# Low parts of nine weights on GpSimd, and another order of slots on three engines, in a two-layer Perceiver kernel

### Which function is being tuned?

```python
x = x + L0_xattn(layernorm(x), ctx_512, ...)   # "x0": causal cross-attention, 16 heads of 32
x = x + L0_attn(layernorm(x), ...)             # "a0": attention with a triangular solve
x = x + L0_ffn(layernorm(x), ...)              # "f0": gated SiLU, weights rounded to fp8
x = x + L1_xattn(layernorm(x), ctx_512, ...)   # "x1": as x0, other weights
x = x + L1_attn(layernorm(x), ...)             # "a1": causal attention with ALiBi
x = x + L1_ffn(layernorm(x), ...)              # "f1": weight replaced by its sign times mean |w|

# a0, for each head:
q, k = rope(q, k)
L = softmax(k @ k.T * scale, strictly below the diagonal) * beta
u = solve_triangular(L + I, v)                 # lower
o = softmax(q @ k.T * scale, causal) @ u
```

### Which lines change?

- GpSimd, not VectorE, subtracts the low parts of the nine weights in `SPLIT_BY_POOL`; a weight's preparation there stands behind the statistics of a tile (x1o: ahead of them). VectorE keeps the others.
- In `slot`, VectorE takes the next rows (`take_a`) before the statistics, which come last; ScalarE takes them before it places the probabilities, and normalises last.
- In the slots of a0, ScalarE rounds the first quarter of the next slot earlier and takes q later; VectorE does all quarters before solve step 3.
- In the last tile of a0, TensorE computes the q-k scores first, VectorE and ScalarE make the probabilities between the solve steps, the first gate and up products are spread over the solve, and the attention product writes the bank `B_KK` in place of `B_O`.
- A semaphore `q_copied` says that qT has been copied.

```diff
 KV_IN_F0 = 5
+SPLIT_BY_POOL = {1: "a0q", 2: "a0k", 3: "a0v", 4: "a0o", 24: "x1o", 25: "a1q", 26: "a1k", 27: "a1v", 28: "a1o"}
+SPLIT_ORDER = [name for name, how, _ in UNITS if how == SPLIT and name != "x0q"]
...
         rope_terms_ready, rotated = sem("rope_terms_ready"), sem("rotated")
-        q_T, k_T, bd_cleared = sem("q_T"), sem("k_T"), sem("bd_cleared")
+        q_T, q_copied, k_T, bd_cleared = sem("q_T"), sem("q_copied"), sem("k_T"), sem("bd_cleared")
         q_mm, k_mm, v_mm, beta_mm = sem("q_mm"), sem("k_mm"), sem("v_mm"), sem("beta_mm")
...
+
+        def o_bank(g):
+
+            return B_KK if last_solve(g) else B_O
...
+            def split_weight(name):
+
+                hi, lo = (slot_mem(n) for n in UNITS[UNIT[name]][2])
+                pool.wait_ge(w_hi, SPLIT_ORDER.index(name) + 1)
+                pool.wait_ge(w_ready, UNIT[name])
+                nc.gpsimd.tensor_tensor(lo, raw[:, UNIT[name] % 2, :], hi.bitcast(F32), ALU.subtract).then_inc(w_ready, 1)
+
...
                 b = i % 2
-                if g - 2 in A0[1:]:
+                if g - 2 in A0:
                     add_rope_terms(g - 2)
+                if SPLIT_BY_POOL.get(g - 3) == "x1o":
+                    split_weight("x1o")
                 pool.wait_ge(stats_ready, i + 1)
...
                                         ALU.mult, ALU.mult).then_inc(rstd_ready, 1)
+                if g - 3 in SPLIT_BY_POOL and SPLIT_BY_POOL[g - 3] != "x1o":
+                    split_weight(SPLIT_BY_POOL[g - 3])
                 if g == ALPHA_AT + 3:
...
                     add_out_bias(LN_ORDER[i - 1])
-                if g - 2 == A0[0]:
-                    add_rope_terms(g - 2)
                 for n in range(2, 2 * TILES):
...
                         act.wait_ge(y_mm, a)
-                    nc.scalar.activation(o_hi[:], ps[:, B_O, :].rearrange("p (k t) -> p k t", k=KT),
+                    nc.scalar.activation(o_hi[:], ps[:, o_bank(g), :].rearrange("p (k t) -> p k t", k=KT),
                                          ACT.Copy).then_inc(o_hi_ready, 1)
...
                     act.wait_ge(score_mm, attn_index(g))
-                    nc.scalar.activation(qT[:], ps[:, B_Q, :], ACT.Copy)
+                    nc.scalar.activation(qT[:], ps[:, B_Q, :], ACT.Copy).then_inc(q_copied, 1)
...
                 quant_quarter(*BESIDE_SOLVE[quarter_at(g, 1)])
-                next_lk(g, 1)
-                next_lk(g, 2)
-                quant_quarter(*BESIDE_SOLVE[quarter_at(g, 2)])
                 if last_solve(g):
+                    exponentials(g)
+                    next_lk(g, 1)
+                    quant_quarter(*BESIDE_SOLVE[quarter_at(g, 2)])
+                    place_p(g)
+                    next_lk(g, 2)
                     normalise(g + 3)
-                    exponentials(g)
-                    place_p(g)
                     nc.scalar.activation(silu_table[:], neg_half[:], ACT.Silu)
                     return
-                take_q(g + 1)
+                next_lk(g, 1)
+                quant_quarter(*BESIDE_SOLVE[quarter_at(g, 2)])
+                next_lk(g, 2)
+                quant_quarter(*BESIDE_SOLVE[quarter_at(g + 1, 0)])
                 take_k(g + 1)
...
                 take_a(g + 2)
+                take_q(g + 1)
                 normalise(g + 3)
-                quant_quarter(*BESIDE_SOLVE[quarter_at(g + 1, 0)])
                 place_p(g)
...
                     exponentials(g)
-                if is_attn(g) and normalised_here(g) and g < F1_STATS:
-                    normalise(g + 3)
                 if g != SIGN_AT:
...
                     take_v(g + 1)
+                take_a(g + 2)
                 place_p(g)
-                take_a(g + 2)
                 take_q(g + 1)
...
                     take_v(g + 1)
-                if normalised_here(g) and (not is_attn(g) or g >= F1_STATS):
+                if normalised_here(g):
                     normalise(g + 3)
...
             steps = [0]
-            splits = [0]
             ctx_tiles = [0]
...
                     slots_free(dve, name)
+                    dve.wait_ge(w_ready, j)
                 last = nc.vector.scalar_tensor_tensor(
...
                 if how == SPLIT:
-                    splits[0] += 1
-                    dve.wait_ge(w_hi, splits[0])
+                    dve.wait_ge(w_hi, SPLIT_ORDER.index(name) + 1)
+                    dve.wait_ge(w_ready, j)
                     if name.endswith("kv"):
...
                     dve.wait_ge(o_hi_ready, attn_index(g) + 1)
-                    nc.vector.tensor_tensor(o_lo[:], ps[:, B_O, :].rearrange("p (k t) -> p k t", k=KT),
+                    nc.vector.tensor_tensor(o_lo[:], ps[:, o_bank(g), :].rearrange("p (k t) -> p k t", k=KT),
                                             o_hi[:].bitcast(F32), ALU.subtract).then_inc(o_lo_ready, 1)
...
                 make_l(g)
+                if last_solve(g):
+                    quarter_beside_solve(g, 0)
+                    solve_step(g, 0)
+                    split_o(g - 1)
+                    causal_shift(g)
+                    solve_step(g, 1)
+                    quarter_beside_solve(g, 1)
+                    probabilities(g)
+                    solve_step(g, 2)
+                    stats_next(g)
+                    residual(g - 1)
+                    solve_step(g, 3)
+                    quarter_beside_solve(g, 2)
+                    solve_step(g, 4)
+                    split_o(g)
+                    return
                 quarter_beside_solve(g, 0)
...
                 take_rest(g + 1)
+                quarter_beside_solve(g, 1)
                 solve_step(g, 2)
-                quarter_beside_solve(g, 1)
+                quarter_beside_solve(g, 2)
                 stats_next(g)
...
                 causal_shift(g)
-                if last_solve(g):
-                    solve_step(g, 4)
-                    probabilities(g)
-                    residual(g - 1)
-                    quarter_beside_solve(g, 2)
-                    split_o(g)
-                    return
-                quarter_beside_solve(g, 2)
                 solve_step(g, 4)
...
                 residual(g - 2)
-                stats_next(g)
                 if is_attn(g):
...
                     probabilities(g)
-                for f in f1_at(g, F1_STATS):
-                    ln_stats(f)
                 if g == 3 * TILES:
...
                     take_rest(g + 1)
-                for name in PREPARE_AT.get(g, ()):
-                    prepare(name)
+                if g == SIGN_AT:
+                    prepare("sign")
                 take_a(g + 2)
+                stats_next(g)
+                for f in f1_at(g, F1_STATS):
+                    ln_stats(f)
                 for f in f1_at(g, F1_SIGN):
...
                     pe.wait_ge(qk_ready, a)
+                if g - 1 in A0:
+                    pe.wait_ge(q_copied, a0_index(g))
                 if a == 2 * TILES:
...
                 pe.wait_ge(v_ready, attn_index(g) + 1)
+                pe.wait_ge(q_copied, a0_index(g) + 1)
                 head_scores(B_V, qT, range(KT)).then_inc(score_mm, 1)
...
                     values = LU[:, h, 0:S] if kind(g) == "a0" else v_sb[:, g % 2, S * h:S * (h + 1)]
-                    last = nc.tensor.matmul(ps[S * r:S * (r + 1), B_O, P * m:P * (m + 1)], values, p_bd[:, h, :],
+                    last = nc.tensor.matmul(ps[S * r:S * (r + 1), o_bank(g), P * m:P * (m + 1)], values, p_bd[:, h, :],
                                             start=True, stop=True)
...
                     score_kk(g)
-                if last_solve(g):
-                    ln_transpose(g + 2)
                 issue(q)
-                if last_solve(g):
-                    gate_up(0, 0)
                 attend(g - 1)
-                if last_solve(g):
-                    gate_up(0, 1)
                 issue(k, 8 if g == A0[0] else 4)
...
                 qk_transpose(g + 1)
-                if transposed_here(g) and not last_solve(g):
+                if transposed_here(g):
                     ln_transpose(g + 2)
...
                 last_solve_step(g)
-                if not last_solve(g):
-                    issue(v, 5)
-                    score_kk(g + 1)
-                    issue(v)
+                issue(v, 5)
+                score_kk(g + 1)
+                issue(v)
+
+            def last_a0_slot(g):
+                y = out_project(g - 1)
+                ln_transpose(g + 2)
+                score_qk(g)
+                attend(g - 1)
+                gate_up(0, 0)
+                gate_up(0, 1)
+                solve_step(g, 0)
+                issue(y, 4)
+                solve_step(g, 1)
+                issue(y, 4)
+                solve_step(g, 2)
+                issue(y)
+                solve_step(g, 3)
+                gate_up(0, 2)
+                last_solve_step(g)
+                gate_up(0, 3)
+                attend(g)
...
                 if n == 0:
```

(14 more changed lines are left out.)

### What did one profiled run look like?

One profiled execution on the slowest core, in us unless ns is written; L12 is line 12 of the kernel. 1 busy time (PEld: TensorE's weight loads), 2 busy tenths in 40 slices (PEclk: granted clock), 3 DMA queues, 4 the chain that ended last, 5 costly groups with the idle time before them and its releaser, 6 DMA issues.

```text
span 729.4 us, 27702 instructions
## 1 busy us (share of the span) xinstructions
PE 672.4 (92%) x12388; PEld 554.9 (76%) x12388; DVE 552.6 (76%) x1031; ACT 361.2 (50%) x632; POOL 114.9 (16%) x202
## 2 busy tenths in 40 slices
PE   8899999989999999888799999998999899999986
PEld 7677777777787877766689999997777687877864
DVE  5799876778878888676495454457999897887767
ACT  4567554636636556363493533344656434334332
POOL 5211121110110110100001010111120411321113
PEclk9799999999999999989899999999999999999999
DMA  8423100002200011010131030021230000000001
GB/s 278 142 89 99 60 1 8 7 4 62 62 3 4 7 58 61 4 60 4 59 105 41 1 116 1 1 76 40 91 124 4 2 1 3 3 2 16 17 30 58
DMA packets 16629, 32.91 MB, mean 45 GB/s; under 512 B 2048, under 2 KB 2176, under 8 KB 16512
## 3 DMA queue, kind: packets, MB, share of 16 engines
q1 hardware_dynamic: 15856, 29.95, 12.2%
q0 software_dynamic: 512, 1.05, 0.7%
q10 hardware_dynamic: 144, 0.15, 0.1%
HBM read 29.05 MB, written 2.10 MB: 43 GB/s over the span
## 4 chain that ended last, share of the span: by engine, by line
PE 62%; DVE 15%; ACT 13%; issue 8%; POOL 1%; DMA 0%; ACTq 0%; DVEq 0%; POOLq 0%
PE ps L1593 12%; PE ps L1441 9%; PE ps L1225 8%; PE ps L1227 8%; PE ps L1229 8%; PE ps L1607 6%; ACT p_bd L597 5%; PE ps L1481 2%; PE ps L1392 2%; PE ps L1257 2%; PE ps L1371 2%; ACT wt L539 2%; DVE sc L874 2%; DVE stats L852 2%; PE ps L1359 1%
## 5 line engine op out<-in xcount | busy, mean ns | idle before, releaser
L1225 PE MATMUL ps<-wt,a_hi 128*128 128x512 f32 x252 | 105.3, 418 | 8.0 <-issue 8.0
L1227 PE MATMUL ps<-wt,a_hi 128*128 128x512 f32 x252 | 101.9, 404 | 0.0
L1229 PE MATMUL ps<-wt,a_lo 128*128 128x512 f32 x252 | 101.6, 403 | 0.0
L597 ACT ACTIVATE p_bd<-sc 32x512 f32<-32x512 f32 x128 | 80.3, 628 | 36.7 <-DVE sc L1021 35.5
L1441 PEld LDWEIGHTS ps<-solve 32*32 32x32 f32 (+2 forms) x5120 | 65.0, 105 | 24.9 <-issue 19.1
L1441 PE MATMUL ps<-solve 32*32 32x64 f32 (+3 forms) x5120 | 72.5, 207 | 11.6 <-issue 9.2
L1593 PE MATMUL ps<-a_hi,wt 128*128 128x256 f32 x320 | 79.3, 288 | 3.0 <-issue 2.7
L485 POOL TENSOR_SCALAR norm<-mean_var 128x1 f32<-128x1 f32 x48 | 11.7, 243 | 434.9 <-DVE mean_var L853 434.6
L1593 PE MATMUL ps<-a_lo,wt 128*128 128x256 f32 x320 | 78.6, 283 | 0.0
L1225 PEld LDWEIGHTS ps<-wt,a_hi 128*128 128x128 f32 x252 | 48.0, 190 | 23.1 <-issue 13.3
L1593 PEld LDWEIGHTS ps<-a_hi,wt 128*128 128x128 f32 x320 | 61.0, 191 | 4.3 <-issue 3.7
(11 more groups left out here) (136 smaller groups left out, 1480.4 us busy)
## 6 DMA issues: line engine op xcount, KB each, us to landing
raw<-gate_w SPq DMA_DIRECT2D x3, 1024.0 KB, 5.1
raw<-up_w SPq DMA_DIRECT2D x3, 1024.0 KB, 5.3
raw<-down_w SPq DMA_DIRECT2D x3, 1024.0 KB, 5.4
raw<-a_wqkv SPq DMA_DIRECT2D x3, 1024.0 KB, 5.1
raw<-x_wo SPq DMA_DIRECT2D x2, 1024.0 KB, 6.2
raw<-a_wo SPq DMA_DIRECT2D x2, 1024.0 KB, 5.3
out<-xres SPq DMA_DIRECT2D x8, 256.0 KB, 2.0
xres<-x SPq DMA_DIRECT2D x1, 1280.0 KB, 9.8
```

The lines of the kernel that those rows point to most:

```text
L597: last = nc.scalar.activation(p_bd[rows, :, rows], heads(pT)[rows, :, :], ACT.Copy)
L1225: nc.tensor.matmul(dst, hi(k), w_hi_of(k), start=(k == 0), stop=False)
L1227: nc.tensor.matmul(dst, hi(k), w_lo_of(k), start=False, stop=False)
L1229: last = nc.tensor.matmul(dst, lo(k), w_hi_of(k), start=False, stop=(k == nk - 1))
```

### How fast was the old version?

| | before |
|---|---|
| median of 3 runs | 732.7 us (724.52 to 734.22) |
| profiled execution, time / span | 731.2 / 729.4 us |
| granted clock of TensorE, mean | 0.977 |
| TensorE matmuls busy | 672.4 us (92%) |
| TensorE weight loads busy | 554.9 us (76%) |
| VectorE busy | 552.6 us (76%) |
| ScalarE busy | 361.2 us (50%) |
| GpSimd busy | 114.9 us (16%) |
| chain that ended last | TensorE 62%, VectorE 15%, ScalarE 13%, issue 8% |

### Did it help?

Change in run time: +3.9%.

The change makes the kernel slower: 755.25 us against 729.81 us (medians of four runs each), a ratio of 1.0389 with a 95% interval of 1.0339 to 1.044 (this ratio, like those further on, is the one on record and need not be the quotient of the medians, here 1.035). In the profiled executions the span grows from 729.4 to 754.2 us.

What follows compares the result with a forecast made beforehand. TensorE was taken to bound the kernel, but not everywhere; savings of 3 + 4 + 2 + 2 + 4.5 = 15.5 us gave a forecast of 717 us, between 706 and 730 us.

Steps and rivals of the forecast that it cites:

- GpSimd's 5.2 us: Cross-attention weight slots: estimated low-part subtraction on GpSimd, mostly beside other work; moving it gains about 0.4 us per weight, 3 us.
- the sum: Whole kernel: predicted savings of 3 + 4 + 2 + 2 + 4.5 = 15.5 us, so 717 us.
- the ring of ScalarE and VectorE: Both cross-attention stages: transposed rows taken earlier and statistics last loosen it, 4 us in the second, 2 us in the first.
- the quarters moved ahead in the solve stage: Solve stage, TensorE busy 201.3 of 214 us: two weight quarters ahead of the last steps free perhaps 2 us.
- hiding the last tile's probabilities: Last solve tile, 347 to 353.5 us: scores first hides nearly all the TensorE idle time, 4 to 5 us.
- The other side: Nine slots stretch 2 us each, last tile gives only 4.5 us: about 746 us; slower by over 2% had 0.06.
- two score shifts: First cross-attention stage: their times, 66.59 and 77.67 us, gave 11.08 us for a slot where a weight is prepared.

### Why was the prediction wrong?

717 us was forecast, with a range of 706 to 730 us; it came to 755.25 us.

The main cause of the loss is where GpSimd's 4.6 us subtraction stands in the slot (the time in which every engine does its part for one tile) once the statistics come last. It closes a ring: statistics, GpSimd's subtraction, the issue of the next context load, its landing 5.6 us later, the taking of the next rows, statistics. That ring lasts 13.82 us in a slot that was 11.08 us. The same subtraction keeps VectorE's subtraction of the row maximum open for 4.0 us. This second cost stands ready when the first is taken away: with the context load issued ahead of the subtraction the hold was 5.3 us and the slot still 13.4 us. Neither half of the change costs this alone: the new order with VectorE subtracting took 731.0 us (ratio 1.0009, 0.9975 to 1.0043), the old order with GpSimd subtracting 736.1 us (1.0067), both together 755.25 us (1.0389).

Point by point:

- That GpSimd's 5.2 us run mostly beside other work, so that the move gains on the path the 0.4 us by which slots with and without a weight differ, 3 us in all: this is the step that failed. The duration was near (4.6 us), but the work was not beside the path: the subtraction stood in GpSimd's program ahead of a context load, which was issued only as it ended (61.13 us), and which ScalarE now wanted ahead of its placing of the probabilities (2.5 us) and no longer behind it. With that load issued ahead of the subtraction ScalarE no longer waited for it (0.5 us in all, against 15.5), but the kernel still took 754.6 us, for then the second cost appeared.
- That second cost was not in the sum at all: two engines' instructions were priced as if they could run together. VectorE's row-maximum subtraction, 0.70 us, lasted 4.00 us while GpSimd subtracted, and 5.31 us with the load issued first. Over the kernel that group grew by 26.5 us against the kernel with the new order alone, more than the 20.3 us that VectorE was spared. This price stood in the trace of the kernel before, near the end of x1, where GpSimd adds parts of a weight beside the same VectorE instruction:

```profile
567.06 2.38 POOL L455 TENSOR_TENSOR raw<-raw 128x1024 f32<-128x1024 f32 x1
...
567.11 2.88 DVE L874 TENSOR_TENSOR sc<-sc,row_max 128x512 f32<-128x512 f32 x1
```

- That the new order loosens the ring of ScalarE and VectorE, worth 4 us in the second cross-attention stage and 2 us in the first: with the order alone the end of the first came 1.8 us earlier (117.1 against 118.9 us), and the second, from the last down product to the sums for f1's scale, went from 80.3 to 79.0 us (one profile each). The direction was right, the size half.
- That 2 us come from the quarters moved ahead in the solve stage: not shown. From the last solve step of the first tile to that of the seventh the kernel with the new order alone took 174.8 us against 176.9, but the six profiles with the new order lie between 174.4 and 177.1 us, and the two with the old one at 175.8 and 176.9.
- That 4.5 us come from hiding the last tile's probabilities: they did come behind the solve, where the time to the first down product fell from 36.1 to 31.4 us with the order alone. But the solve of that tile, counted from the last step of the tile ahead to its own, grew from 29.0 to 36.5 us, as the probabilities now stand between its steps and the chain runs through them ahead of the fourth. This price was not in the sum. In that stretch TensorE was idle for 7.7 us in place of 4.2, and its granted clock was 0.86 in place of 0.94; the fourth solve step, whose products took 1.84 us in the tile ahead, took 2.79 us. From the first solve product to the first down product the whole took 261.6 us against 260.5.
- The other side was put rightly as a mechanism, GpSimd between the statistics and the issue of the next context load, at 2 us for nine slots and 746 us in all. A loss of over 2% was given 6 chances in 100. The slots of x0 with GpSimd's subtraction lost 2.7 to 3.3 us and those of x1 0.3 to 3.3 us, and the last tile gave nothing back on the whole, so even this case was too fast by 9 us.

The prediction read 66.59 and 77.67 us as the ends of two score shifts; they are their starts, and the 11.08 us between them stay the same.

What stays open: how far slots would fall with neither ring nor stall and the subtraction still on GpSimd. With the new order alone the x0 slots without a weight are 8.71 and 9.21 us apart, against 10.72 and 10.53 before, so there is room. No run placed the subtraction in the new order where VectorE has only instructions of one SBUF operand, and none put a semaphore wait between its quarters.

### What carries over to other kernels?

Before work is given to an engine that looks idle, list what stands behind it in that engine's queue and who waits for that, and follow this round to the start: 4.6 us in front of a 64 KB load closed a ring of 13.8 us. Then list which instructions of the neighbour engine run in the same microseconds and read two SBUF operands, for the freed time can come back as a stall there. The trace of the kernel before may hold its price already, as it did here (2.88 us in place of 0.70). When two such costs run side by side, taking away one shows almost nothing (754.6 us against 755.25), so test each without the other before one is acquitted.

### What did the hardware show that was not expected?

- A held VectorE instruction need not be let in between back-to-back GpSimd instructions: with the subtraction cut into four, behind a context load, it stayed open for 5.70 us, past the end of all four. In another slot, where it came near the end of the first of four, it took 0.71 us and GpSimd's four took 5.91 us in place of 5.00. In the kernel before it did come in between two GpSimd adds, the second of which waits for a semaphore of the first: held from 567.11 us, it ended 0.55 us behind the first add, and the second, of 128x512, took 1.61 us where others of that size take 1.30. The Trainium skill, SBUF — State Buffer, section "SBUF: two separate sides", has the one that starts first keep the pair (the ports that the two engines share) for its whole instruction. The second and third case fit that; the first does not follow from it.
- By the trace, VectorE's instruction can start first and lose all the same: with the load first, it started 0.14 us ahead of GpSimd's subtraction (56.39 against 56.53 us), while GpSimd was still issuing the load (55.66 to 56.50 us). That the issue of the load holds it does not follow: in the kernel before, the same subtraction lies inside such an issue and takes its usual time:

```profile
55.47 0.84 POOL L442 DMA_DIRECT2D ctx_raw<-ctxT  x1
...
55.51 0.69 DVE L874 TENSOR_TENSOR sc<-sc,row_max 128x512 f32<-128x512 f32 x1
```

- TensorE's clock can make a wait dearer. In the kernel after, TensorE was busy for 1.45 of the 3 us from 52 to 55 us, and between 55 and 61 us the granted clock was 0.50, the lower of its levels (1.2 GHz); projection products took 0.63 us there and 0.39 to 0.40 us from 62 us on. A like wait one slot later (busy for 1.73 of the 3 us from 67 to 70 us) left it at 1.00.
